# First stage of a two-layer convolution kernel: blur in four 64x64 float32 quarters, ScalarE copies it out, GpSimd adds x

## What was changed

The two float16 parts, the remainder, and the scaling of the blur weights that went with them are gone: ScalarE writes one float32 tile `xn`. A blur works on two groups at a time. The weights are block diagonal, with the two channels of a tile in the upper and lower 64 rows; each float32 matmul uses one block, and the four of a tap take the four 64x64 quarters of the array: channel `t` of group `x` goes to PSUM bank `2 * two + t`, in the half `t ^ x`. ScalarE copies each half bank to its place in `x_out`, and GpSimd adds x there. One power of both sets of variances replaces two, the statistics of the sum are taken one slot later, and the averages alternate between two PSUM banks. The core of the diff (tile and semaphore declarations, TensorE's slot and the one-time preparation are left out; `TWO` is 2, `H2` is 64, `NORM_LAG, BLUR_LAG, ADD_LAG, X1_LAG = 2, 3, 4, 5`, `xn` has a ring of 4):

```diff
-        def normalize(i, k):
+        def normalize(i, k, g):
             r = k % N_RING
-            act.wait_ge(norm_ready, i * STEPS + k + 1)
-            if has(i, k, 2):
-                act.wait_ge(lo_ready, i * (STEPS * GPS) + GPS * (k - 1))
-            if has(i, k, N_RING):
-                act.wait_ge(blurred, i * (STEPS * GPS) + GPS * (k - N_RING + 1))
-            for g in range(GPS):
-                src = group(x_in[:, k % X_RING, :], W, W, 0, g)
-                for dst in (group(xn_hi[:, r, :], XP, W, 2, g), group(xn[:, k % U_RING, :], W, W, 0, g)):
-                    nc.scalar.activation(dst, src, ACT.Identity, bias=norm_b[:, k % 2, g:g + 1],
-                                         scale=norm_s[:, k % 2, g:g + 1]).then_inc(hi_ready, 1)
-
-        act.wait_ge(setup, 5)
-        for k in range(N_RING):
-            normalize(0, k)
-        with act.Fori(0, B - 1) as i:
-            for k in range(N_RING, N_RING + STEPS):
-                normalize(i, k)
-        for k in range(N_RING, STEPS):
-            normalize(B - 1, k)
+            if g == 0:
+                act.wait_ge(norm_ready, i * STEPS + k + 1)
+                if has(i, k, N_RING):
+                    act.wait_ge(blurred, i * (STEPS * TWO) + TWO * (k - N_RING + 1))
+            nc.scalar.activation(group(xn[:, r, :], XP, W, 2, g), group(x_in[:, k % X_RING, :], W, W, 0, g),
+                                 ACT.Identity, bias=norm_b[:, k % 2, g:g + 1],
+                                 scale=rstd[:, k % 2, g:g + 1]).then_inc(xn_ready, 1)
+
+        def keep_blur(i, k, two):
+            r = k % OUT_RING
+            if two == 0 and has(i, k, OUT_RING):
+                act.wait_ge(x1_stored[r], i * (32 * STEPS // OUT_RING) + 32 * (k // OUT_RING))
+                act.wait_ge(local_done, i * STEPS + k - OUT_RING + X1_LAG + 1)
+            act.wait_ge(blurred, i * (STEPS * TWO) + TWO * k + two + 1)
+            for x in range(2):
+                for t in range(2):
+                    at = H2 * (t ^ x)
+                    nc.scalar.activation(
+                        group(x_out[H2 * t:H2 * t + H2, r, :], W, W, 0, 2 * two + x).rearrange("p m h w -> p m (h w)"),
+                        ps[at:at + H2, 2 * two + t, :].rearrange("p (m n) -> p m n", m=2), ACT.Copy)\
+                        .then_inc(blur_kept, 1)
+
+        def slot(i, k):
+            for two in range(TWO):
+                if has(i, k, BLUR_LAG):
+                    keep_blur(i, k - BLUR_LAG, two)
+                if has(i, k, NORM_LAG):
+                    normalize(i, k - NORM_LAG, 2 * two)
+                    normalize(i, k - NORM_LAG, 2 * two + 1)
+
+        act.wait_ge(setup, SETUP_A)
+        pipeline(act, slot)
 
...
-        def blur(i, k, g):
-
-            n = i * (STEPS * GPS) + GPS * k + g
-            pe.wait_ge(lo_ready, n + 1)
+        def blur(i, k, two):
+
+            n = i * (STEPS * GPS) + GPS * k + 2 * two
+            wait_apart(pe, pe_apart, xn_ready, n + 2)
             if has(i, k, 1):
-                pe.wait_ge(x_added, n - GPS + 1)
-            parts = [(band_hi, xn_hi), (band_hi, xn_lo), (band_lo, xn_hi)]
+                wait_apart(pe, pe_apart, blur_kept, 2 * n + 4 - 2 * GPS)
             for v in range(TAPS0):
-                for j, (weights, data) in enumerate(parts):
-                    mm = nc.tensor.matmul(ps[:, g, :], weights[:, v, :], group(data[:, k % N_RING, :], XP, W, v, g),
-                                          start=(v == 0 and j == 0), stop=(v == TAPS0 - 1 and j == 2))
+                for t in range(2):
+                    for x in range(2):
+                        rows, to = slice(H2 * t, H2 * t + H2), H2 * (t ^ x)
+                        mm = nc.tensor.matmul(ps[to:to + H2, 2 * two + t, :], band[rows, v, rows],
+                                              group(xn[rows, k % N_RING, :], XP, W, v, 2 * two + x),
+                                              start=(v == 0), stop=(v == TAPS0 - 1))
             mm.then_inc(blurred, 1)
 
...
     @block.gpsimd
     def _(pool):
         nc.gpsimd.memset(power[:], -0.5).then_inc(setup, 1)
-        for buf in (xn_hi, xn_lo):
-            rows = buf[:].rearrange("p r (a w) -> p (r a) w", w=XP)
-            nc.gpsimd.memset(rows[:, :, 0:2], 0.0).then_inc(setup, 1)
-            nc.gpsimd.memset(rows[:, :, 2 + W:], 0.0).then_inc(setup, 1)
-        pool.wait_ge(setup, 5)
+        rows = xn[:].rearrange("p r (a w) -> p (r a) w", w=XP)
+        nc.gpsimd.memset(rows[:, :, 0:2], 0.0).then_inc(setup, 1)
+        nc.gpsimd.memset(rows[:, :, 2 + W:], 0.0).then_inc(setup, 1)
+        pool.wait_ge(setup, SETUP_A)
+
+        def add_x(i, k, g):
+            r = k % OUT_RING
+            pool.wait_ge(blur_kept, i * (2 * STEPS * GPS) + 2 * (GPS * k + g + 1))
+            out = group(x_out[:, r, :], W, W, 0, g).rearrange("p m h w -> p m (h w)")
+            nc.gpsimd.tensor_tensor(out, out, group(x_in[:, k % X_RING, :], W, W, 0, g)
+                                    .rearrange("p m h w -> p m (h w)"), ALU.add).then_inc(x_added, 1)
 
         def slot(i, k):
+            adds = has(i, k, ADD_LAG)
+            if adds:
+                add_x(i, k - ADD_LAG, 0)
+                add_x(i, k - ADD_LAG, 1)
             if has(i, k, 1) or has(i, k, X1_LAG + 1):
                 pool.wait_ge(var_eps_done, i * STEPS + k)
-            if has(i, k, 1):
-                nc.gpsimd.tensor_tensor(norm_s[:, (k - 1) % 2, :], var_eps[:, 0:GPS], power[:], ALU.pow)\
+            if has(i, k, 3):
+                pool.wait_ge(xn_ready, i * (STEPS * GPS) + GPS * (min(k - 2, NS) if isinstance(i, int) else k - 2))
+            if k >= 1 and (has(i, k, 1) or has(i, k, X1_LAG + 1)):
+                c = columns(i, k - 1)
+                nc.gpsimd.tensor_tensor(rstd[:, (k - 1) % 2, c], var_eps[:, c], power[:, c], ALU.pow)\
                     .then_inc(rstd_done, 1)
-            if has(i, k, X1_LAG + 1):
-                img, s = where(i, k - X1_LAG - 1)
-                nc.gpsimd.tensor_tensor(table_s[:, img, s * GPS:(s + 1) * GPS], var_eps[:, GPS:], power[:], ALU.pow)\
-                    .then_inc(rstd1_done, 1)
-            if has(i, k, 1):
-                for g in range(GPS):
-                    r = (k - 1) % N_RING
-
-                    pool.wait_ge(hi_ready, i * (2 * STEPS * GPS) + 2 * GPS * (k - 1) + 2 * g + 2)
-                    nc.gpsimd.tensor_tensor(group(xn_lo[:, r, :], XP, W, 2, g),
-                                            group(xn[:, (k - 1) % U_RING, :], W, W, 0, g),
-                                            group(xn_hi[:, r, :], XP, W, 2, g), ALU.subtract).then_inc(lo_ready, 1)
+            if adds:
+                add_x(i, k - ADD_LAG, 2)
+                add_x(i, k - ADD_LAG, 3)
 
...
-            nc.vector.tensor_scalar(var_eps[:, c], ps[:, VAR_BANK, c], EPS, UP ** -2, ALU.add, ALU.mult)\
+            nc.vector.tensor_scalar(var_eps[:, c], ps[:, VAR_BANK, c], EPS, None, ALU.add)\
                 .then_inc(var_eps_done, 1)
 
...
         def offsets(i, k):
+            dve.wait_ge(rstd_done, i * STEPS + k + 1)
             if has(i, k):
-                dve.wait_ge(rstd_done, i * STEPS + k + 1)
-                offset(ps[:, MEAN_BANK, 0:GPS], norm_s[:, k % 2, :], norm_b[:, k % 2, :], norm_ready)
+                offset(ps[:, MEAN_BANKS[k % 2], 0:GPS], rstd[:, k % 2, 0:GPS], norm_b[:, k % 2, :], norm_ready)
             if has(i, k, X1_LAG):
                 img, s = where(i, k - X1_LAG)
-                dve.wait_ge(rstd1_done, i * STEPS + k - X1_LAG + 1)
-                offset(ps[:, MEAN_BANK, GPS:2 * GPS], table_s[:, img, s * GPS:(s + 1) * GPS],
+                nc.vector.tensor_copy(table_s[:, img, s * GPS:(s + 1) * GPS], rstd[:, k % 2, GPS:2 * GPS])
+                offset(ps[:, MEAN_BANKS[k % 2], GPS:2 * GPS], rstd[:, k % 2, GPS:2 * GPS],
                        table_b[:, img, s * GPS:(s + 1) * GPS], table_done)
-
-        def add_x(i, k, g):
-            r = k % OUT_RING
-            dve.wait_ge(blurred, i * (STEPS * GPS) + GPS * k + g + 1)
...
         def slot(i, k):
             now, now1 = has(i, k), has(i, k, X1_LAG)
             before = k >= 1 and (has(i, k, 1) or has(i, k, X1_LAG + 1))
-            adds = has(i, k, BLUR_LAG)
             last = None
             if before:
                 spreads(i, k - 1)
             if now:
                 dve.wait_ge(x_loaded[k % X_RING], i * (16 * STEPS // X_RING) + 16 * (k // X_RING + 1))
                 last = local_stats(x_in[:, k % X_RING, :], 0)
-            if adds:
-                add_x(i, k - BLUR_LAG, 0)
             if before:
                 add_eps(i, k - 1)
             if now1:
@@ -412,35 +404,14 @@
                 last = local_stats(x_out[:, (k - X1_LAG) % OUT_RING, :], 1)
             if last is not None:
                 last.then_inc(stats_chain, 1)
-            if adds:
-                add_x(i, k - BLUR_LAG, 1)
+            if now or now1:
+                aggregate(i, k)
             if before:
```

(61 more changed lines are left out.)

## What the kernel has to compute

```python
def _gn(v, G=32, eps=1e-5):            # 32 groups of 16 channels
    g = v.reshape(B, G, C // G, H, W)
    m = jnp.mean(g, axis=(2, 3, 4), keepdims=True)
    s = jnp.var(g, axis=(2, 3, 4), keepdims=True)
    return ((g - m) / jnp.sqrt(s + eps)).reshape(v.shape)

# layer 0: a 4x4 blur of every channel by itself, kernel = outer([1,3,3,1]) / sum, padding (2, 1)
x = x + lax.conv_general_dilated(_gn(x).reshape(N * C, 1, H, W), flip(kernel)[None, None],
                                 window_strides=(1, 1), padding=((2, 1), (2, 1)))
# layer 1: group norm of x, two 1x1 convolutions, per-pixel 3x3 tap weights, their sum, and x added
x = x + _L1_conv_ref(_gn(x), w_v, w1, gn_gamma, gn_beta, w2, b2)
```

## Baseline

| | |
|---|---|
| time, median of 3 | 5607.56 us |
| the profiled execution's own time | 5605.75 us |
| its span in the profile | 5603.9 us |
| TensorE matmul busy | 4975.9 us (89%) |
| VectorE busy | 4973.1 us (89%) |
| GpSimd busy | 4478.9 us (80%) |
| ScalarE busy | 2091.0 us (37%) |
| HBM read / written | 405.08 / 268.44 MB |

### Profiler output for the unedited kernel

How to read it: one execution, slowest core, us unless ns; L and a number is a source line. 1 busy time by engine, 2 the same in 40 slices (tenths; PEclk the granted TensorE clock), 3 DMA queues, 4 the chain that set the end, 5 groups by cost and what they waited for, 6 DMA issues and landing times.

```text
span 5603.9 us, 136362 instructions
## 1 busy us (share of the span) xinstructions
PE 4975.9 (89%) x50768; PEld 2426.7 (43%) x50768; DVE 4973.1 (89%) x8383; ACT 2091.0 (37%) x3121; POOL 4478.9 (80%) x2333
## 2 busy tenths in 40 slices
PE   7999999999798989898898989898898989898873
PEld 3444444444344434344444434344444434343432
DVE  7778787877379999999999999999999999999998
ACT  4555555555332333333332333333332333333321
POOL 4555555555169999998998989898998989898999
PEclk9999999999899999999999999999999999999987
DMA  6677767766433323333233323333233323333221
GB/s 190 190 193 193 191 190 192 194 188 170 116 99 99 114 96 103 99 99 109 81 114 99 114 92 106 97 100 107 84 114 99 112 92 108 97 99 110 84 69 61
DMA packets 868659, 681.82 MB, mean 122 GB/s; under 512 B 555840, under 2 KB 818368, under 8 KB 851520
## 3 DMA queue, kind: packets, MB, share of 16 engines
q1 hardware_dynamic: 868032, 673.64, 40.3%
HBM read 405.08 MB, written 268.44 MB: 120 GB/s over the span
## 4 chain that ended last, share of the span: by engine, by line
PE 36%; DVE 18%; issue 10%; POOL 5%; ACT 4%; DVEq 1%; DMA 0%; ACTq 0%; POOLq 0%; SPq 0%
PE ps L698 17%; PE ps L682 12%; PE ps L712 6%; POOL acc L943 5%; DVE prod_p L994 5%; DVE ps L1035 3%; DVE ps L1038 2%; DVE ps L994 2%; DVE acc L1041 2%; DVE prod_d L994 2%; DVE six_t L959 2%; ACT xs L795 1%; ACT t L856 1%; ACT val L843 1%; DVE dev_t L975 1%
## 5 line engine op out<-in xcount | busy, mean ns | idle before, releaser
L943 POOL TENSOR_TENSOR acc<-acc,prod_p 128x1024 f32<-128x1024 f32 x1536 | 3650.0, 2376 | 385.7 <-DVE acc L1041 159.5
L698 PE MATMUL ps<-xm,wv 128*32 128x256 f32 (+1 forms) x32768 | 2111.9, 418 | 120.7 <-ACT val L843 89.7
L994 DVE TENSOR_TENSOR prod_p<-ps,val 128x1024 f32<-128x1024 f32 x1536 | 1847.2, 1209 | 65.3 <-POOL acc L943 62.8
L698 PEld LDWEIGHTS ps<-xm,wv 128*32 128x32 f32 x32768 | 1070.4, 112 | 1163.5 <-issue 555.9
L323 POOL TENSOR_TENSOR xn_lo<-xn,xn_hi 128x512 f16<-128x512 f32 x512 | 557.6, 1089 | 476.4 <-ACT xn L243 476.4
L843 ACT ACTIVATE val<-ps 128x512 f32<-128x512 f32 (+1 forms) x640 | 345.4, 555 | 1328.2 <-PE ps L698 1038.3
L994 DVE TENSOR_TENSOR prod_d<-ps,val 128x512 f32<-128x512 f32 x1024 | 692.4, 676 | 148.4 <-ACT ps L849 144.9
L278 PE MATMUL ps<-xn_hi,band_lo 128*128 128x512 f16 x2048 | 783.0, 382 | 0.0
L278 PE MATMUL ps<-xn_lo,band_hi 128*128 128x512 f16 x2048 | 782.9, 382 | 0.0
L278 PE MATMUL ps<-xn_hi,band_hi 128*128 128x512 f16 x2048 | 782.3, 382 | 0.0
L712 PE MATMUL ps<-t,w 128*32 128x256 f32 x9216 | 570.8, 405 | 228.0 <-ACT t L856 118.9
(11 more groups left out here) (75 smaller groups left out, 3330.4 us busy)
## 6 DMA issues: line engine op xcount, KB each, us to landing
x_in<-x SPq DMA_DIRECT2D x128, 1024.0 KB, 7.9
x<-x_out SPq DMA_DIRECT2D x256, 512.0 KB, 5.2
acc<-x SPq DMA_DIRECT2D x1024, 128.0 KB, 2.6
out<-acc SPq DMA_DIRECT2D x256, 512.0 KB, 2.7
xm<-x SPq DMA_DIRECT2D x192, 512.0 KB, 5.8
xs<-x SPq DMA_DIRECT2D x64, 512.0 KB, 6.4
wv<-wvt SPq DMA_DIRECT2D x1, 1024.0 KB, 7.7
w<-w1t SPq DMA_DIRECT2D x1, 512.0 KB, 8.4
```

The lines of the kernel that those rows point to most:

```text
L698: mm = nc.tensor.matmul(ps[32 * q:32 * q + 32, b, at:at + ROWS[u] * W], wv[:, kt, (m + x) * 32:(m + x + 1) * 32], xm[:, kt, r0:r0 + ROWS[u ...
L943: nc.gpsimd.tensor_tensor(acc[:, r, :], acc[:, r, :], prod_p[:, k % P_RING, :], ALU.add).then_inc(p_added, 1)
L994: return nc.vector.tensor_tensor(dst.rearrange("p (m r w) -> p m r w", m=count, w=W), taps_of(tap).rearrange("p (m r w) -> p m r w", m=1, ...
```

## On the chip

The edit saved 4.1% of the run time.

The kernel takes 5374.27 us (median of four runs, 5372.34 to 5376.56), against 5607.7 us before (median of four runs): a ratio of 0.9585 with a 95% interval of 0.9569 to 0.9602, 233 us less. The profiled execution has a span of 5373.8 us.

A forecast was written before the change was run, and what follows sets the result against it. Four engines at 7 to 7.7 us, with in-order waits between them, were taken to bound a first-stage step at 8.6 us instead of 11.0; 2.4 x 128 = 307 us saved, 5607.6 - 307 = 5300 us, range 5215 to 5420.

The forecast's parts named there:

- Four quarters run together: First stage, TensorE: four 64x64 quarters run side by side like the second stage's strips, 64 records x 0.11 = 7.0 us.
- TensorE's sum, about 7.5 us: First stage, per step: 7.0 us for 64 float32 matmul records, about 7.5 us with the statistics.
- VectorE, 6.9 us: First stage, per step: VectorE loses the add, keeps eight statistics of 0.68 us and about 1.5 us of small work.
- small work: VectorE's work in a first-stage step besides the eight statistics, taken as about 1.5 us.
- ScalarE, 7 to 7.7 us: First stage, per step: four normalizes of about 0.72 us and eight half-partition copies out of PSUM of 0.50 to 0.60 us.
- DMA, 7.7 us: First stage, per step: 0.70 of 11.0 us is 7.7 us of work at full share, bytes unchanged.
- GpSimd, 5.7 us: First stage, per step: four adds of 1.1 to 1.2 us and a power of 1.0 us.
- A step won't be as short as the longest: First stage: with four engines between 7 and 7.7 us and in-order waits between them, a step takes 8.6 us.
- The rival that would have made it slower: First stage: quarters run only two at a time, a step takes 14.6 us, the kernel 6068 us; slower given 0.11.

## Afterwards

### Why the prediction of 5300 us had the direction right and was 74 us short

**The main cause.** The first stage is faster because its blur costs TensorE less: 48 matmuls of 16-bit data, one after the other, filled nearly the whole step of 11.0 us; 32 float32 matmuls of 64x64, four at a time, take 2 x 3.70 = 7.40 us. With the same matmuls on two quarters of the array in place of four the kernel took 6104.17 us. Only 1.8 of the roughly 2.9 us that this frees arrived, because VectorE became the limit: three small operations with their inputs in SBUF (the square and the sum of the spread, on eight columns, and a copy of four) waited until the GpSimd add under way ended, 1.06 to 1.20 us each in place of 0.16 to 0.17. With two of the three (square and sum) reading one operand from PSUM the kernel took 5243.18 us; with GpSimd's power also writing the table, so that the copy is gone, 5240.81 us; against 5374.27 us. With the code of all three untouched but the GpSimd adds cut to 16 of 512 columns, so that none was under way beside them, they took 0.16 to 0.17 us again, and the kernel 5242.88 us. So 133.5 us, 1.04 us for each of 128 steps, is the price of the waits. The three waits together are longer, 2.9 us a step; they cost only 1.04 because the step can't fall below 8.1 us, which TensorE fills (293.74 of 300 us busy; that it and not the close ScalarE or DMA sets this floor is not tested).

This is what the Trainium skill states on the page "SBUF — State Buffer", section "Who interferes with whom": a VectorE instruction with two SBUF inputs contends with a GpSimd instruction that reads SBUF, a copy can as well in a mode that uses both ports, and the one that comes second blocks until the first is done. The trace agrees: square, sum and copy end 0.02 to 0.03 us behind the end of an add. In which mode the copy ran no run here shows.

**Four quarters run together: right.** The prediction took 0.11 us a record from the second stage's strips; the trace has 7.40 us for 64 records, 0.116 us. On the page "TensorEngine Tiling (Array Packing)", section "Key Properties", the Trainium skill says that different tiles can load weights and multiply in parallel; 116 ns with four quarters against 225 ns with two agrees.

**TensorE's sum, about 7.5 us: short by 0.6 us.** Once the three VectorE operations no longer waited, the step was 8.1 us with TensorE busy 293.74 of 300 us. The blur was 7.40 us where 7.0 had been taken, the two statistics matmuls with what surrounds them about 0.7 us where 0.5 had been.

**VectorE, 6.9 us: the step that failed.** The prediction charged the "small work" 1.5 us from its durations in the kernel before, where the square took 0.22 us and the sum 0.17. It kept these durations without asking which of the operations share SBUF access with GpSimd. GpSimd made four subtractions of 1.09 us a step there too, but some 0.32 us apart, and square and sum mostly ran in such a gap; a square that began inside a subtraction lasted 0.51 us. The four adds of 1.27 us that took their place leave no gap, and the change added the copy, which waits too. VectorE was busy 292.59 of 300 us, 9.0 us a step; without the waits, with all three operations changed, 231.16 of 300 us, 6.2 us a step.

**ScalarE, 7 to 7.7 us, and DMA, 7.7 us: right.** ScalarE was busy 252.28 of 300 us, which is 7.7 us of 9.20. The DMA share of 0.85 is 7.8 us of 9.20, and 0.96 of 8.1 is 7.8 again. The DMA engines didn't set the step of the changed kernel: with the three VectorE operations changed their share was higher, 0.96, and the kernel faster.

**GpSimd, 5.7 us: short, without effect.** It was busy 213.50 of 300 us, 6.5 us a step: the power on eight columns took 1.65 us where 1.0 was taken, the duration of one on four columns, and GpSimd still had time to spare.

**"A step won't be as short as the longest": wrong in its reason, and lucky.** 0.9 us was added to the longest engine's 7.7 us for in-order waits between engines, giving 8.6 us. Without VectorE's waits the step was 8.1 us, TensorE's own sum. By luck the 0.9 us covered the 0.6 us missing on TensorE and part of VectorE's wait, which is why 5300 came within 74 us of 5374.

**The rival that would have made it slower** (two quarters at a time, a step of 14.6 us and 6068 us) had the right size: with only two quarters used, a step took 14.9 us and the kernel 6104.17 us. It isn't what the four quarters do.

### What to carry to other kernels

When work moves to GpSimd, list what VectorE runs beside it, down to the operations on a few columns: one that takes both inputs from SBUF can last as long as the GpSimd instruction under way, and the profile books that as busy. Compare the mean duration of unchanged small operations before and after; where it has grown to the length of a GpSimd instruction, put one operand in PSUM or make the GpSimd instructions shorter (both gave about 130 us here). That such an operation ran beside GpSimd before without waiting is no assurance: here it had run in gaps of 0.32 us, which the change closed. And a pipeline whose lags leave every engine a step ahead can run at the sum of its fullest engine, as here at 8.1 us, so allowance for coupling has to be found in the rows rather than added.

### What the runs showed of the hardware

- A VectorE square of 8 columns with its input in SBUF lasted 1.06 us beside GpSimd adds of 1.27 us, 0.52 us beside adds of 0.73 us and 0.17 us with no add under way; with one operand from PSUM, where it also wrote, it lasted 0.17 us during adds of 1.28 us.
- A copy of 4 columns within SBUF lasted 1.17 us beside the adds of 1.27 us and 0.16 us with none under way.
- Float32 matmul records of 64x64 by 512 columns came every 116 ns with four quarters in use and every 225 ns with two.
- A GpSimd add of 512 float32 columns took 1.27 us and one of 256 took 0.73 us; its power took 1.65 us for eight columns and 1.01 to 1.02 us for four.
- ScalarE's copy of 64 partitions by 512 columns out of PSUM took 592 ns, as much as the 598 ns that the full 128 partitions took in the second stage of the kernel before.
